# Expert stage of a GNN and MoE kernel: layer norm two groups ahead, top two right behind the logits, shared chunk in two output products

## The chip, the cores and the metric

The kernel runs on one core of a Trainium2 chip. The metric is the device time in microseconds, the median of several runs; the kernel before took 1399.97 us (three runs, 1399.8 to 1402.99).

Engines in the text: PE multiplies matrices (PEld is its weight load), DVE is the vector engine, ACT the scalar (activation) engine, POOL the GpSimd, SP issues the loads and stores. Each has a queue of its own that runs in order; they wait for each other through semaphores.

## The reference

10000 nodes with 512 features. A graph layer comes first (batch norm, mean over incoming edges, a convolution, linear attention over the first 64 nodes, batch norm, residual). The change is in the second layer, a mixture of experts on a layer-normed row:

```
y = layernorm(x)                                  # x: result of the graph layer
logits = y @ Wg + bg                              # 8 experts
weights, selected = top_k(logits, 2); weights = softmax(weights)
h  = relu(y @ W1[e] + b1[e])                      # 8 experts of 64 hidden units
out = sum_e comb[e] * (h[e] @ W2[e] + b2[e])      # comb: the two weights, else 0
hs = relu(y @ Ws1 + bs1)                          # shared expert, 64 hidden units
out = out + 0.5 * (hs @ Ws2 + bs2)
x = x + out
```

## The kernel before, in words

The kernel has stages one behind the other: scan and edges, `combine_nodes` (from 512 to 728 us of the span; it writes z, the graph layer's result before its second batch norm, to HBM) and `experts` (from 728 us to the end). The diff touches the last two.

**Groups.** `experts` works on 20 groups of 4 tiles of 128 rows (512 rows; the last group has two whole tiles and one of 16 rows, so there are 79 tiles). `in_fours` runs groups 0 to 3 unrolled, groups 4 to 15 as three turns of a hardware loop of four groups, and groups 16 to 19 unrolled. Each engine has a function `step(i, r)` with its work for group i, in the order in which it is written; that order and the semaphores are all that sets the sequence.

**Precision.** Each product of matrices is made in fp32r from a high and a low part of both operands: high x high, high x low, low x high, three matmuls for one.

**A group's way.** SP loads the group's rows of x and of z. POOL multiplies z by batch norm's scale (`scale`, L1603). DVE adds z to the rows (`add_z`, L1719), adds batch norm's shift (`add_shift`, L1728), takes the statistics (L1736) and aggregates them (L1743, L1746); POOL makes the reciprocal root (`rstd`, L1595), DVE the shift (L1753), ACT the normalised y (L1638). PE transposes y tile by tile into two banks (L1890); ACT copies that to `y_high` (L1647), DVE takes the rest, `y_low` (`low`, L1762). All of that is done for group i+1 within step i, before group i+1's matmuls.

**Hidden chunks.** PE makes five chunks of 128 hidden units by 512 rows, each 4 x 3 matmuls (L1899): the gate chunk (8 logits in partitions 0 to 7, the shared expert's 64 units in partitions 64 to 127) and four expert chunks. ACT takes the logits (L1671) and the shared units (L1675, L1678) from the gate chunk; PE transposes the logits back to rows (L1957); DVE finds the top two and their softmax (L1827 to L1851) with one exponential on ACT (L1682) and leaves the combination weights in `comb_in`; PE transposes these (L1965) and ACT copies them to partitions 0 to 31 of the shared chunk (L1686). For each expert chunk PE spreads its weights over the partitions (`spread`, L1915), ACT makes the relu (L1662), DVE the product of the two (`weigh`, L1811), ACT its high part (L1667), POOL its low part (L1628). The shared chunk's low part is POOL's too (L1619).

**Output.** For each tile of group i-1, in step i, PE adds 15 matmuls in one bank (L1936): five chunks (the shared one, `SH`, first) of three products. DVE adds the bank to the rows (L1773), and SP stores them (L1564). `rows` has four buffers, so the load of group i+2's rows waits for the store of group i-2 (L1546).

**Weights.** In `combine_nodes`, SP loads the experts' weights behind the first group's save (L1163 to L1173), ACT and DVE split them into high and low parts in the slack of later groups (L1271, L1348).

Of the kernel before, what the change touches and what calls it, by code (L numbers as in the profile page):

```python
# [1066 lines left out]
def combine_nodes(nc, scope, z, t, bank, ident, node_affine, attn_rows, bias_rows, bn2_rows, ew, gsum, zbuf):  # L1067
# [14 lines left out]
    w_in, w_out = sb("w_in", [P, DC, CH * P]), sb("w_out", [P, CH, D])  # L1082
    w_out_scale = sb("w_out_scale", [P, 1])
    iota_i = sb("iota_i", [P, GT, NE], I32)
# [34 lines left out]
    LOADS = NE + 10  # L1119
# [16 lines left out]
    def _(sp):  # L1136
# [24 lines left out]
        def load_experts():  # L1161
            for e in range(NE):
                sp.dma_start(w_in[:, :, e * F:(e + 1) * F],  # L1163
                             t["L0_ffn_W1"][e].rearrange("(c p) f -> p c f", p=P)).then_inc(e_loaded, 16)
            sp.dma_start(w_in[:, :, SH * P + HALF:CH * P],
                         t["L0_ffn_Ws1"].rearrange("(c p) f -> p c f", p=P)).then_inc(e_loaded, 16)
            sp.dma_start(w_out[:, 0:HC, :],
                         t["L0_ffn_W2"].rearrange("(c e) f d -> (e f) c d", e=2)).then_inc(e_loaded, 16)
            for k in range(2):
                sp.dma_start(w_out[k * NE:(k + 1) * NE, SH, :], t["L0_ffn_b2"]).then_inc(e_loaded, 16)  # L1170
            sp.dma_start(w_out[2 * NE:2 * NE + 1, SH, :],
                         t["L0_ffn_bs2"].rearrange("(a d) -> a d", a=1)).then_inc(e_loaded, 16)
            sp.dma_start(w_out[HALF:P, SH, :], t["L0_ffn_Ws2"]).then_inc(e_loaded, 16)  # L1173

# [30 lines left out]
    def _(pool):  # L1205
# [6 lines left out]
                                base=-2 * NE, pattern=[[0, 1]], channel_multiplier=1).then_inc(tables, 1)  # L1212
# [21 lines left out]
    def _(act):  # L1234
# [28 lines left out]
        def split_high(i):  # L1263
# [4 lines left out]
            if W_OUT <= i < W_OUT + CH:  # L1268
                k = i - W_OUT
                act.wait_ge(e_set, 3)  # L1270
                nc.scalar.activation(w_out_high[:, k, :], w_out[:, k, :], ACT.Copy).then_inc(out_high_ready, 1)  # L1271
# [21 lines left out]
    def _(dve):  # L1293
# [41 lines left out]
        def split_low(i):  # L1335
# [4 lines left out]
            if i == W_IN:  # L1340
                dve.wait_ge(e_loaded, 16 * LOADS)
                dve.wait_ge(tables, 3)
                nc.vector.tensor_scalar(w_out[:, SH, :], w_out[:, SH, :], w_out_scale[:, 0:1], None, ALU.mult
                                        ).then_inc(e_set, 1)
            if W_OUT < i <= W_OUT + CH:
                k = i - W_OUT - 1
                dve.wait_ge(out_high_ready, k + 1)
                nc.vector.tensor_tensor(w_out_low[:, k, :], w_out[:, k, :], w_out_high[:, k, :], ALU.subtract)  # L1348
# [122 lines left out]
def experts(nc, scope, z, t, bank, ident, bn2_rows, ew, zbuf, out):  # L1471
# [116 lines left out]
    def _(pool):  # L1588
# [19 lines left out]
        scale(1, 1)  # L1608

        def step(i, r):  # L1610
            s = r % 2
            width = sum(group_tiles(z, i))
            pool.wait_ge(shared_high, i + 1)

            pool.wait_ge(ln_rstd_ready, i + 1)
            pool.wait_ge(scaled, count_of(i + 1, len(group_tiles(z, i + 1))) if next_group(z, i, 1) else
                         count_of(i, z.LAST_T))
            wait_unless_first(pool, hid_low_ready, HC * i)
            nc.gpsimd.tensor_tensor(hid_low[HALF:P, s, SH, 0:width], shared_relu[HALF:P, 0:width],  # L1619
                                    hid_high[HALF:P, s, SH, 0:width], ALU.subtract).then_inc(shared_low, 1)  # L1620
            pool.wait_ge(shared_low, i + 1)
            if next_group(z, i, 2):
                scale(i + 2, s)
            if next_group(z, i, 1):
                rstd(i + 1)
            for c in range(HC):
# [7 lines left out]
    def _(act):  # L1634
        def layernorm(i, r):
            act.wait_ge(ln_ready, i + 1)
            for tile, n in enumerate(group_tiles(z, i)):
                nc.scalar.activation(y[0:n, tile, :], rows[0:n, r, tile, :], ACT.Identity,  # L1638
                                     bias=ln_shift[0:n, tile:tile + 1], scale=ln_rstd[0:n, tile:tile + 1]
                                     ).then_inc(y_ready, 1)  # L1640
# [10 lines left out]
        layernorm(0, 0)  # L1651
# [3 lines left out]
        def step(i, r):  # L1655
            s = r % 2
            width = sum(group_tiles(z, i))
            more = next_group(z, i, 1)
# [6 lines left out]
            def hidden_high(c):  # L1665
# [15 lines left out]
            nt = len(group_tiles(z, i))  # L1681
            nc.scalar.activation(ratio[:, 0:nt], gap[:, 0:nt], ACT.Exp).then_inc(ratio_ready, 1)  # L1682
            relu(0)
            relu(1)
            act.wait_ge(comb_transposed, i + 1)
            nc.scalar.activation(hid_high[0:COMB, s, SH, 0:width], gate_bank[0:COMB, 0:width], ACT.Copy  # L1686
                                 ).then_inc(comb_ready, 1)
            if more:
                layernorm(i + 1, (r + 1) % 4)
                high(i + 1, 1 - s, 0)  # L1690
            hidden_high(0)
            relu(2)
            if more:
                high(i + 1, 1 - s, 1)
            hidden_high(1)
            if more:
                high(i + 1, 1 - s, 2)
            hidden_high(2)
            if more:
                high(i + 1, 1 - s, 3)  # L1700
            relu(3)
# [5 lines left out]
    def _(dve):  # L1707
# [68 lines left out]
        for tile in range(GT + 2):  # L1776
            if tile < GT:
                add_z(0, 0, tile)
            if 0 < tile <= GT:
                add_shift(0, 0, tile - 1)  # L1780
            if tile > 1:
                last = statistics(0, 0, tile - 2)
        finish_statistics(0, o, last)
        shift(0)

        nc.vector.memset(zero3[:], 0.0)
        o.then(nc.vector.memset(comb_in[:], 0.0))
        nc.vector.memset(comb_in[:, :, 2 * NE:2 * NE + 1], 1.0)
        for s in range(2):
            nc.vector.tensor_copy(hid_high[0:HALF, s, SH, :], zero3[:])  # L1790
            nc.vector.tensor_copy(hid_low[0:HALF, s, SH, :], zero3[:])
        for tile in range(GT):
            low(0, 0, tile)
        BASE = o.n
        BY_STEP = 12

        def step(i, r):
# [3 lines left out]
            so = Order(dve, dve_order3, BASE + BY_STEP * i)  # L1801
            more = next_group(z, i, 1)
            after = (r + 1) % 4
# [10 lines left out]
            if more:  # L1814
                for tile in range(GT):
                    add_z(i + 1, after, tile)
                    if tile > 0:
                        add_shift(i + 1, after, tile - 1)
                    if tile > 1:
                        last = statistics(i + 1, after, tile - 2)  # L1820
            output(i - 1, (r - 1) % 4, 0)

            in_register(dve, i + 1)
# [26 lines left out]
            nc.vector.tensor_copy(comb_in[:, 0:nt, 0:NE], comb_high[:, 0:nt])  # L1850
            nc.vector.tensor_tensor(comb_in[:, 0:nt, NE:2 * NE], comb[:, 0:nt], comb_high[:, 0:nt],  # L1851
                                    ALU.subtract).then_inc(comb_in_ready, 1)
            if more:
                add_shift(i + 1, after, 3)
            output(i - 1, (r - 1) % 4, 1)
            if more:
                last = statistics(i + 1, after, 2)
                last = statistics(i + 1, after, 3) or last
                finish_statistics(i + 1, so, last)
                shift(i + 1)  # L1860
            output(i - 1, (r - 1) % 4, 2)
            weigh(0)
            if more:
                low(i + 1, 1 - s, 0)
            weigh(1)
            if more:
                low(i + 1, 1 - s, 1)
            output(i - 1, (r - 1) % 4, 3)
            weigh(2)
            if more:  # L1870
                low(i + 1, 1 - s, 2)
                low(i + 1, 1 - s, 3)
                assert so.n == BY_STEP, so.n
# [137 lines left out]
```

## Time and profile before

| | |
|---|---|
| median of 3 runs | 1399.97 us (1399.8 to 1402.99) |
| profiled execution | 1401.13 us, span 1399.4 us |
| busy in the span | PE 1223.2, DVE 919.7, POOL 667.4, ACT 637.2 us |
| group 1's start to the end | 611.85 us: PE 601.79, DVE 408.81, POOL 247.72, ACT 235.84 us |

The span is the profiler's record of one execution; the time around it (1.7 us) is launch and end. All positions in the text are microseconds from the span's start. "Busy" joins overlapping operations; matmuls overlap in the pipeline, so the time between two starts is less than the duration of one.

### The profile page before, as it was taken

The page shows a single profiled execution, that of the slowest core. Times are in us where ns is not written, and L with a number is a line of the kernel's source. Part 1 is how long each engine was busy: PE and PEld are TensorE (multiplying, and loading weights), DVE is VectorE, ACT ScalarE, POOL GpSimd, SP SyncE. Part 2 cuts the span into 40 slices and gives each one's busy share as a digit, 9 for nine tenths or more (in the row PEclk, how much of TensorE's full clock was granted, in tenths as well). Part 3 has the DMA queues.
Part 4 walks back from the last instruction along what each step waited for, and adds up shares of the span by engine and source line. Part 5 has one row for each costly group of instructions (what it writes and reads, how often), then busy time and mean ns, then how long its engine had stood idle before and what let it go on. Part 6 is the DMA issues. An engine that isn't in the chain of part 4 may idle for free. (4 is left out here: it accounts for less than half of the span.)

```text
span 1399.4 us, 16800 instructions
## 1 busy us (share of the span) xinstructions
PE 1223.2 (87%) x5394; PEld 844.0 (60%) x5394; DVE 919.7 (66%) x2351; ACT 637.2 (46%) x1029; POOL 667.4 (48%) x526
## 2 busy tenths in 40 slices
PE   5978799989998956777754899999999999999998
PEld 0312487777777811111113688888878877888886
DVE  7577577766667544676747766677677767666652
ACT  3363556555556514666532444344433333443431
POOL 5798266767767432233324444444444444444321
PEclk9999899999999979999985999999999999999999
DMA  9999378778877669999945022233322322222101
GB/s 346 325 335 346 94 148 146 149 138 145 151 141 135 88 155 306 329 332 334 325 148 190 31 90 91 91 109 105 118 90 97 113 91 90 90 90 83 72 35 46
DMA packets 119212, 221.78 MB, mean 158 GB/s; under 512 B 14704, under 2 KB 19852, under 8 KB 119134
## 3 DMA queue, kind: packets, MB, share of 16 engines
q1 hardware_dynamic: 101214, 178.75, 38.0%
q0 software_dynamic: 17920, 42.12, 17.0%
q8 instruction: 33, 0.54, 0.2%
q14 instruction: 45, 0.37, 0.1%
HBM read 137.12 MB, written 83.72 MB: 158 GB/s over the span
## 5 line engine op out<-in xcount | busy, mean ns | idle before, releaser
L1628 POOL TENSOR_TENSOR hid_low<-work,hid_high 128x512 fp32r<-128x512 f32 (+1 forms) x80 | 107.1, 1339 | 231.9 <-ACT hid_high L1667 231.9
L453 POOL DMA_INDIRECT gsum<-arena,scatter_at x80 | 129.1, 1614 | 93.1 <-DMA gsum<-arena,scatter_at 61.7
L1899 PE MATMUL bank<-y_high,w_in_high 128*128 128x512 f32 (+1 forms) x400 | 162.5, 406 | 1.4 <-DVE y_low L1762 1.4
L1936 PE MATMUL bank<-w_out_high,hid_high 128*128 128x512 f32 (+1 forms) x395 | 159.3, 403 | 0.7 <-issue 0.7
L1899 PE MATMUL bank<-y_high,w_in_low 128*128 128x512 f32 (+1 forms) x400 | 156.9, 392 | 0.0
L1899 PE MATMUL bank<-y_low,w_in_high 128*128 128x512 f32 (+1 forms) x400 | 156.8, 392 | 0.0
L1936 PE MATMUL bank<-w_out_high,hid_low 128*128 128x512 f32 (+1 forms) x395 | 156.1, 395 | 0.0
L1936 PE MATMUL bank<-w_out_low,hid_high 128*128 128x512 f32 (+1 forms) x395 | 155.7, 394 | 0.0
L1228 POOL TENSOR_TENSOR square_sum<-square_sum,z_square 128x512 f32<-128x512 f32 x39 | 59.9, 1536 | 139.9 <-ACT z_square L1260 139.9
L986 PE MATMUL bank<-w_low,sum_high 128*128 128x512 f32 x320 | 125.6, 392 | 0.0
L986 PE MATMUL bank<-w_high,sum_low 128*128 128x512 f32 x320 | 125.6, 392 | 0.0
L1418 PE MATMUL bank<-z_rows,ones 128*1 128x512 f32 (+1 forms) x158 | 82.9, 608 | 48.7 <-DVE z_rows L1327 47.1
L986 PE MATMUL bank<-w_high,sum_high 128*128 128x512 f32 x320 | 125.3, 391 | 0.3 <-DVE w_low L805 0.3
L1603 POOL TENSOR_TENSOR z_in<-z_in,bn_rows 128x512 f32<-128x512 f32 (+1 forms) x79 | 115.4, 1492 | 7.4 <-DMA z_in<-zbuf 5.4
L1773 DVE TENSOR_TENSOR rows<-rows,bank 128x512 f32<-128x512 f32 (+1 forms) x79 | 53.8, 681 | 87.0 <-PE bank L1936 87.0
L852 PE MATMUL bank<-ring,node_affine 128*1 128x512 f32 (+1 forms) x158 | 80.8, 659 | 33.3 <-POOL node_affine L404 33.3
L968 PE MATMUL bank<-same,h_high 128*128 128x256 f32 x320 | 84.3, 299 | 28.2 <-DVE h_low L722 28.2
L1662 ACT ACTIVATE work<-bank,b_hidden 128x512 f32<-128x512 f32 (+1 forms) x80 | 54.1, 678 | 115.1 <-PE bank L1899 114.0
L477 ACT ACTIVATE h_square<-ring,node_affine 128x512 f32<-128x512 f32 (+1 forms) x79 | 59.5, 807 | 81.4 <-DVE node_affine L584 71.7
L1315 DVE SCALAR_TENSOR_TENSOR sum_in<-sum_in,inv_deg,bank 128x512 f32<-128x512 f32 (+1 forms) x79 | 58.2, 737 | 57.5 <-PE bank L1412 57.5
L1728 DVE TENSOR_TENSOR rows<-rows,bn_rows 128x512 f32<-128x512 f32 (+1 forms) x79 | 94.2, 1192 | 0.0
L418 POOL DMA_INDIRECT ring<-in_x,src_col x80 | 80.7, 1008 | 23.5 <-issue 23.0
(257 smaller groups left out, 2743.0 us busy)
## 6 DMA issues: line engine op xcount, KB each, us to landing
gsum<-zeros SPq DMA_DIRECT2D x20, 1032.0 KB, 15.7
sum_in<-gsum SPq DMA_DIRECT2D x19, 1032.0 KB, 7.6
ring<-in_x SPq DMA_DIRECT2D x19, 1024.0 KB, 13.5
x_in<-in_x SPq DMA_DIRECT2D x19, 1024.0 KB, 9.9
zbuf<-z_rows SPq DMA_DIRECT2D x19, 1024.0 KB, 5.1
z_in<-zbuf SPq DMA_DIRECT2D x19, 1024.0 KB, 5.2
rows<-in_x SPq DMA_DIRECT2D x19, 1024.0 KB, 5.5
out<-rows SPq DMA_DIRECT2D x19, 1024.0 KB, 4.3
```

The lines of the kernel that those rows point to most:

```text
L418: nc.gpsimd.indirect_dma_start(edge_x[:, j % RING, b, :], None, x[:, :], bass.IndirectOffsetOnAxis(ap=src_col[:, 2 * j + b:2 * j + b + 1], ...
L453: nc.gpsimd.indirect_dma_start(gsum[:, :], bass.IndirectOffsetOnAxis(ap=scatter_at[:, j % 4, b:b + 1], axis=0), rows_out[:, j % 4, b, :], ...
L852: last = nc.tensor.matmul(x_bank[0:1, :], node_affine[0:n, a, 0:1], node_x[0:n, slot[J], k, :], start=(a == 0), stop=(a == z.FULL), skip_g ...
L968: last = nc.tensor.matmul(bank[2 * s + half][:, c % 2 * EDGES:(c % 2 + 1) * EDGES], part[:, s, a, c * P:(c + 1) * P], same[:, j % 3, a, :] ...
L986: last = nc.tensor.matmul(bank[4 + 2 * s + b][:], m[:, s, k, at], w[:, k, :], start=(k == 0 and m is sum_high and w is w_high), stop=(k == ...
L1228: nc.gpsimd.tensor_tensor(square_sum[0:n, :], square_sum[0:n, :], z_square[0:n, tile, :], ALU.add).then_inc(pool_summed, 1)
L1418: nc.tensor.matmul(x_bank[0:1, :], ones2[0:n, :], z_rows[0:n, i % AHEAD, tile, :], start=(i == 0 and tile == 0), stop=(i == NG - 1 and til ...
L1603: nc.gpsimd.tensor_tensor(z_in[0:n, s, tile, :], z_in[0:n, s, tile, :], bn2_rows[0:n, 0, :], ALU.mult).then_inc(scaled, 1)
L1628: nc.gpsimd.tensor_tensor(hid_low[:, s, c, 0:width], product[:, c % 2, 0:width], hid_high[:, s, c, 0:width], ALU.subtract).then_inc(hid_lo ...
L1728: nc.vector.tensor_tensor(rows[0:n, r, tile, :], rows[0:n, r, tile, :], bn2_rows[0:n, 1, :], ALU.add).then_inc(x1_ready, 1)
L1899: last = nc.tensor.matmul(psum[:, 0:width], w[:, k, c * P:(c + 1) * P], m[:, s, k, 0:width], start=(k == 0 and m is y_high and w is w_in_h ...
L1936: last = nc.tensor.matmul(out_bank[tile % 2][0:n, :], m[:, s, k, at], w[:, k, :], start=(k == order[0] and m is hid_high and w is w_out_high),
```

## The change

**Shared chunk in two products.** The shared chunk's partitions 0 to 63 are mostly empty (weights in 24 of them, a one for the bias). Now `hid_high` holds the shared units' high part in partitions 64 to 127 and their low part (made by DVE from ACT's two results) in 0 to 63; `hid_low` holds the combination weights in 0 to 31 (high, low, high, and two ones) and the shared units' high part again in 64 to 127. `w_out_high` holds Ws2's high part in both halves, `w_out_low` Ws2's low part in 64 to 127 and the high and low parts of the biases b2 and bs2 in the lower rows. Two products (hid_high x w_out_high, hid_low x w_out_low) give what three gave.

**Order.** Layer norm's sums and statistics are made two groups ahead (for i+2 in step i), y in two halves; the top two stands first in DVE's step; PE transposes y of group i+1 ahead of the first outputs and comb_in ahead of chunk 1; POOL's shared subtraction is gone; DVE makes group 1's layer norm ahead of the first step.

Cut to its core:

```diff
# combine_nodes: weights
-    w_in, w_out = sb("w_in", [P, DC, CH * P]), sb("w_out", [P, CH, D])
+    w_in, w_out = sb("w_in", [P, DC, CH * P]), sb("w_out", [P, CH + 1, D])
...
+            for k in range(3):
+                sp.dma_start(w_out[k * NE:(k + 1) * NE, SH, :], t["L0_ffn_b2"]).then_inc(e_loaded, 16)
             for k in range(2):
-                sp.dma_start(w_out[k * NE:(k + 1) * NE, SH, :], t["L0_ffn_b2"]).then_inc(e_loaded, 16)
...
+                sp.dma_start(w_out[3 * NE + k:3 * NE + k + 1, SH, :],
+                             t["L0_ffn_bs2"].rearrange("(a d) -> a d", a=1)).then_inc(e_loaded, 16)
             sp.dma_start(w_out[HALF:P, SH, :], t["L0_ffn_Ws2"]).then_inc(e_loaded, 16)
+            for k in range(2):
+                sp.dma_start(w_out[k * HALF:(k + 1) * HALF, CH, :], t["L0_ffn_Ws2"]).then_inc(e_loaded, 16)
...
# ACT
+                    nc.scalar.activation(w_out_high[:, SH, :], w_out[:, CH, :], ACT.Copy, scale=0.5
+                                         ).then_inc(out_high_ready, 1)
+                    nc.scalar.activation(w_out_low[:, SH, :], w_out[:, SH, :], ACT.Copy).then_inc(out_high_ready, 1)
# DVE
+                    o.then(nc.vector.tensor_scalar(takes_high[:], takes_low[:], -1.0, 1.0, ALU.mult, ALU.add))
+                    nc.vector.tensor_scalar(w_out[:, CH, :], w_out_low[:, SH, :], takes_high[:, 0:1], None, ALU.mult)
+                    o.then(nc.vector.tensor_tensor(w_out[:, SH, :], w_out[:, SH, :], w_out_low[:, SH, :],
+                                                   ALU.subtract))
+                    nc.vector.scalar_tensor_tensor(w_out_low[:, SH, :], w_out[:, SH, :], takes_low[:, 0:1],
+                                                   w_out[:, CH, :], ALU.mult, ALU.add)
...
# experts, POOL: the step
+            if next_group(z, i, 2):
+                scale(i + 2, s)
+            hidden_low(0)
+            hidden_low(1)
+            if next_group(z, i, 2):
+                rstd(i + 2)
+            hidden_low(2)
+            hidden_low(3)
...
# ACT: the step, behind logits_T and shared_relu
+            nc.scalar.activation(hid_low[HALF:P, s, SH, 0:width], shared_relu[HALF:P, 0:width], ACT.Copy)
             nc.scalar.activation(hid_high[HALF:P, s, SH, 0:width], shared_relu[HALF:P, 0:width], ACT.Copy
                                  ).then_inc(shared_high, 1)
+            relu(0)
+            if isinstance(i, int) and i == 0:
+                layernorm(1, 1, (0, 1))
+            if more:
+                high(i + 1, 1 - s, 0)
+                high(i + 1, 1 - s, 1)
             act.wait_ge(gap_ready, i + 1)
             nc.scalar.activation(ratio[:, 0:nt], gap[:, 0:nt], ACT.Exp).then_inc(ratio_ready, 1)
+            if more:
+                layernorm(i + 1, (r + 1) % 4, (2, 3))
             act.wait_ge(comb_transposed, i + 1)
+            nc.scalar.activation(hid_low[0:COMB, s, SH, 0:width], gate_bank[0:COMB, 0:width], ACT.Copy
                                  ).then_inc(comb_ready, 1)
             if more:
+                high(i + 1, 1 - s, 2)
+            relu(1)
             hidden_high(0)
             if more:
                 high(i + 1, 1 - s, 3)
+            relu(2)
+            hidden_high(1)
+            hidden_high(2)
+            if next_group(z, i, 2):
+                layernorm(i + 2, (r + 2) % 4, (0, 1))
             relu(3)
             hidden_high(3)
...
# DVE: before the first step normalise(0), memsets, lows of group 0, normalise(1); the step:
+            dve.wait_ge(shared_high, i + 1)
+            nc.vector.tensor_tensor(hid_high[0:HALF, s, SH, 0:width], shared_relu[HALF:P, 0:width],
+                                    hid_high[HALF:P, s, SH, 0:width], ALU.subtract).then_inc(shared_low, 1)
...
+            lows(0)
+            output(i - 1, (r - 1) % 4, 0)
+            lows(1)
             output(i - 1, (r - 1) % 4, 1)
+            if two_more:
+                for tile in range(GT):
+                    add_z(i + 2, later, tile)
+            weigh(0)
+            lows(2)
+            if two_more:
+                add_shift(i + 2, later, 0)
+                add_shift(i + 2, later, 1)
             output(i - 1, (r - 1) % 4, 2)
+            lows(3)
+            if two_more:
+                add_shift(i + 2, later, 2)
+                last = statistics(i + 2, later, 0)
+                last = statistics(i + 2, later, 1) or last
             weigh(1)
+            if two_more:
+                add_shift(i + 2, later, 3)
+                last = statistics(i + 2, later, 2) or last
+                last = statistics(i + 2, later, 3) or last
+                finish_statistics(i + 2, so, last)
             output(i - 1, (r - 1) % 4, 3)
             weigh(2)
+            if two_more:
+                shift(i + 2)
             weigh(3)
...
# PE: output's products, then the step
+                    if k == SH:
+                        pairs = ((hid_high, w_out_high), (hid_low, w_out_low))
+                    else:
+                        pairs = ((hid_high, w_out_high), (hid_high, w_out_low), (hid_low, w_out_high))
...
             hidden(i, s, SH, gate_bank, gate_done)
+            expert_chunk(i, s, 0)
...
             last.then_inc(logits_back, 1)
+            transposes(0, 1)
+            output(i - 1, 1 - s, 0)
             output(i - 1, 1 - s, 1)
...
             last.then_inc(comb_transposed, 1)
+            transposes(2)
+            expert_chunk(i, s, 1)
+            spread(i, s, 0)
             output(i - 1, 1 - s, 2)
+            transposes(3)
             expert_chunk(i, s, 2)
             spread(i, s, 1)
             output(i - 1, 1 - s, 3)
             spread(i, s, 2)
             expert_chunk(i, s, 3)
             spread(i, s, 3)
```

## Rows read from the trace of the kernel before

**Rows 1.** The page's 40 slices of 35 us: PE's busy share in tenths.

```profile
PE   5978799989998956777754899999999999999998
```

**Rows 2.** Stretches: busy PE, PEld, DVE, ACT, POOL; clock, DMA share, GB/s.

```profile
787.55:1399.40 611.85, 601.79 (x2835) 486.38 (x2834) 408.81 (x1019) 235.84 (x391) 247.72 (x181) 1.00 0.25 88
1074.97:1106.51 31.54, 31.54 (x149) 25.60 (x149) 22.61 (x55) 12.80 (x22) 13.69 (x10) 1.00 0.29 100
```

**Rows 3.** Chain of waits in a normal group (start us, us, what).

```profile
1074.97 2.79 PE bank L1899 x12
1077.75 3.49 PE bank L1936 x15
1081.25 0.34 PE bank L1957 x4
1081.59 2.98 PE bank L1899 x12
...
1106.51 2.79 PE bank L1899 x12
```

**Rows 4.** The same chain: starts of groups 8, 9, 12 and, after it, 13.

```profile
1008.24 2.80 PE bank L1899 x12
...
1043.45 2.79 PE bank L1899 x12
...
1138.02 2.80 PE bank L1899 x12
...
1171.92 2.79 PE bank L1899 x12
```

**Rows 5.** Timeline at the loop's turns: DVE, PE, ACT, POOL.

```profile
1012.28 1.30 DVE L1719 TENSOR_TENSOR rows<-rows,z_in 128x512 f32<-128x512 f32 x2 [2.82 <-issue]
1013.49 1.78 DVE L1728 TENSOR_TENSOR rows<-rows,bn_rows 128x512 f32<-128x512 f32 x1
...
1026.53 0.66 PE L1965 MATMUL bank<-ident,comb_in 128*128 128x128 f32 x4 [2.42 <-DVE comb_in L1851]
...
1011.07 0.68 ACT L1671 ACTIVATE logits_T<-bank,b_hidden 8x512 f32<-8x512 f32 x1 [0.94 <-PE bank L1899]
...
1013.36 1.36 POOL L1619 TENSOR_TENSOR hid_low<-shared_relu,hid_high 64x512 fp32r<-64x512 f32 x1 [1.86 <-ACT hid_high L1678]
```

**Rows 6.** DVE's timeline: top two's first and last, an add alone.

```profile
764.74 0.39 DVE L1827 MAX8 top<-bank 128x8 f32<-128x8 f32 x4 [2.20 <-PE bank L1957]
...
772.17 0.18 DVE L1851 TENSOR_TENSOR comb_in<-comb,comb_high 128x32 f32<-128x32 f32 x1
...
1023.21 0.38 DVE L1827 MAX8 top<-bank 128x8 f32<-128x8 f32 x4
...
1026.29 0.18 DVE L1851 TENSOR_TENSOR comb_in<-comb,comb_high 128x32 f32<-128x32 f32 x1
...
1079.03 0.68 DVE L1719 TENSOR_TENSOR rows<-rows,z_in 128x512 f32<-128x512 f32 x1
...
1084.24 0.67 DVE L1773 TENSOR_TENSOR rows<-rows,bank 128x512 f32<-128x512 f32 x1
```

**Rows 7.** DMA issues in one group: median us to landing (last number).

```profile
out<-rows SPq DMA_DIRECT2D x2, 1024.0 KB, 4.3
rows<-in_x SPq DMA_DIRECT2D x1, 1024.0 KB, 5.6
```

**Rows 8.** Timeline at the expert stage's start: casts, first y_low.

```profile
751.26 1.05 ACT L1647 ACTIVATE y_high<-bank 128x512 fp32r<-128x512 f32 x2
751.28 1.48 DVE L1790 CAST hid_high<-zero 64x512 fp32r<-64x512 f32 x1
...
753.02 1.27 DVE L1762 TENSOR_TENSOR y_low<-bank,y_high 128x512 fp32r<-128x512 f32 x2
```

**Rows 9.** Stage before: stretch of 40 us, and one weight load's issue.

```profile
600.00:640.00 40.00, 30.88 (x84) 7.41 (x83) 28.89 (x57) 25.98 (x42) 12.41 (x8) 1.00 0.97 329
...
L1173 SPq DMA_DIRECT2D w_out<-in_L_ffn_Ws x1: 482/482/482, 546.6 to 546.6; - x1
```

More of the change, by code:

```diff
@@ L1608, in _ @@
         scale(1, 1)
+        rstd(1)
         def step(i, r):
@@ L1612, in step, with hidden_low @@
             width = sum(group_tiles(z, i))
[L1613 to L1626, printed above, removed]
+            def hidden_low(c):
                 pool.wait_ge(hid_high_ready, HC * i + c + 1)
@@ L1634, in _, with layernorm @@
     def _(act):
-        def layernorm(i, r):
+        def layernorm(i, r, tiles):
             act.wait_ge(ln_ready, i + 1)
[L1637 to L1640, printed above, removed]
+            for tile in tiles:
+                if tile < len(group_tiles(z, i)):
+                    n = group_tiles(z, i)[tile]
+                    nc.scalar.activation(y[0:n, tile, :], rows[0:n, r, tile, :], ACT.Identity,
+                                         bias=ln_shift[0:n, tile:tile + 1], scale=ln_rstd[0:n, tile:tile + 1]
+                                         ).then_inc(y_ready, 1)
         def high(i, s, tile):
@@ L1774, in output, with normalise @@
                                             out_bank[tile % 2][0:n, :], ALU.add).then_inc(out_ready, 1)
[L1776 to L1784, printed above, removed]
+        def normalise(i, r, order):
+            for tile in range(GT + 2):
+                if tile < GT:
+                    add_z(i, r, tile)
+                if 0 < tile <= GT:
+                    add_shift(i, r, tile - 1)
+                if tile > 1:
+                    last = statistics(i, r, tile - 2)
+            finish_statistics(i, order, last)
+            shift(i)
+        normalise(0, 0, o)
         nc.vector.memset(zero3[:], 0.0)
         o.then(nc.vector.memset(comb_in[:], 0.0))
-        nc.vector.memset(comb_in[:, :, 2 * NE:2 * NE + 1], 1.0)
+        nc.vector.memset(comb_in[:, :, 3 * NE:3 * NE + 2], 1.0)
         for s in range(2):
-            nc.vector.tensor_copy(hid_high[0:HALF, s, SH, :], zero3[:])
             nc.vector.tensor_copy(hid_low[0:HALF, s, SH, :], zero3[:])
@@ L1800, in step @@
             nt = len(group_tiles(z, i))
-            so = Order(dve, dve_order3, BASE + BY_STEP * i)
+            last_group = isinstance(i, int) and i == NG - 1
+            so = Order(dve, dve_order3, BASE + (TOP + FINISH) * i - (FINISH if last_group else 0))
             more = next_group(z, i, 1)
-            after = (r + 1) % 4
+            two_more = next_group(z, i, 2)
+            later = (r + 2) % 4
             def weigh(c):
@@ L1812, in weigh, with lows @@
                                         spread_bank[:, 0:width], ALU.mult).then_inc(product_ready, 1)
[L1814 to L1821, printed above, removed]
+            def lows(*tiles):
+                if more:
+                    for tile in tiles:
+                        low(i + 1, 1 - s, tile)
+            dve.wait_ge(shared_high, i + 1)
+            nc.vector.tensor_tensor(hid_high[0:HALF, s, SH, 0:width], shared_relu[HALF:P, 0:width],
+                                    hid_high[HALF:P, s, SH, 0:width], ALU.subtract).then_inc(shared_low, 1)
             in_register(dve, i + 1)
@@ L1947, in step, with transposes @@
             tiles = group_tiles(z, i)
+            def transposes(*which):
+                if more:
+                    for tile in which:
+                        y_transposes(i + 1, tile)
             pe.wait_ge(y_low_ready, count_of(i, len(tiles)))
             hidden(i, s, SH, gate_bank, gate_done)
-            output(i - 1, 1 - s, 0)
+            expert_chunk(i, s, 0)
             in_register(pe, i + 1)
```

79 lines of the change are left out of this document (27 added, 52 removed).

## The prediction

> **What bounds the kernel now.** I read the page's slices first [rows 1]: in the second half of the span, the expert stage, PE stands at 9 in nearly every one. The table by stretches comes next [rows 2]: from group 1 to the end (611.85 us) PE is busy 601.8, DVE 408.8, ACT 235.8, POOL 247.7, at a granted clock of 1.00 and a DMA share of 0.25, so data movement does not bound this stage; one undisturbed group (31.54 us) has PE busy all of it, DVE 22.6.
>
> A busy row is not a price. One output matmul is shown with some 0.4 us, but the chain of waits shows 15 of them in 3.49 us, which is 0.2327 us each, and 12 of a hidden chunk in 2.79 [rows 3]. The chain walks down PE with no gap through a whole group. Adding its pieces (hidden: 4 x 2.79 and 2.98; outputs 4 x 3.49; spreads 4 x 0.23; transposes 0.34, 0.44 and 4 x 0.44) gives 31.5, the distance of two group starts, 1074.97 to 1106.51 [rows 3]. So a matmul taken out of PE's queue is worth its full 0.2327.
>
> Two groups are longer. Group 8 goes from 1008.24 to 1043.45 (35.21) and group 12 from 1138.02 to 1171.92 (33.90) [rows 4]: 3.67 and 2.36 more than 31.54, 6.0 together. Both are the first of a turn of the loop of four groups. There DVE stands still (2.82 us in group 8) with no releaser ("issue"), then its adds for the next group's layer norm start together with POOL's scaling and alternate with it, and the top two that is queued behind them comes too late: in group 8 PE waits 2.42 for comb_in [rows 5], and a shorter wait for y follows. I count the distance of the group starts, which holds every small loss.
>
> **The change, part by part.** *Shared chunk in two products:* each of 79 output tiles loses one of its 15 matmuls: 79 x 0.2327 = 18.4 us, all on the path. The price elsewhere per group: ACT gets one more copy (0.6, as for y_high's below), DVE gets the subtraction of the shared chunk (0.68 for a 128x512 one) and POOL loses it (1.36) [rows 5, 6]. Busy sums become DVE about 23.3, ACT 13.4, POOL 12.3 in a group of 31.54 - 4 x 0.233 = 30.6 us. None is near the bound by its sum; only by its order can one be.
>
> *Order in a group.* I laid the new queues out against PE's pieces, from the start of the gate chunk (t = 0). Gate chunk to 2.8, chunk 0 to 5.6, logits back 5.9, two y transposes 6.8, outputs 0 and 1 (3.26 each) to 13.4, comb transposes 13.8, y transpose 14.25, chunk 1 17.1, spread 0 17.3, output 2 20.6, y transpose 21.0, chunk 2 23.8, spread 1 24.0, output 3 27.3, spread 2 27.5, chunk 3 30.3, spread 3 30.6. Four places where it could stand:
> (a) logits: ACT needs 2 x 0.68 after 3.0, so 4.4, against 5.6.
> (b) comb transposes at 13.4: ACT's two copies end at 5.65, DVE's subtraction at 6.3 to 7.4 (POOL has begun to scale at about 4), then top two and weights. That chain ran 3.2 us with POOL still (1023.21 to 1026.47) and 7.6 with POOL scaling beside it (764.74 to 772.35) [rows 6]. Here POOL's four tiles (5.4 to 6.7) have already run 3 us when it starts, so I take 5: ready at 12.1, 1.3 early. Full contention gives 15.0, 1.6 late.
> (c) spread 3 at 30.3 needs the product of chunk 2: spread 1's result at 24.2, then on DVE a product 0.65, one add 0.6, two statistics 1.2, aggregate and epsilon 0.7, an output add 0.6, the product 0.65: 28.6, and 30.0 if POOL's 1.3 us subtraction blocks one of them. 0.3 to 1.7 early.
> (d) add_z(i+2) at 14.5 needs the rows loaded. SP issues that load when the store of group i-2 has landed: last output add at 28.3 of the group before, store 4.3, load 5.6 [rows 7], so about 8 to 9 here; 5 early. It was a whole group early before. SP's order is unchanged, and load_z behind it keeps a group of room.
> So a steady group costs 0 beyond PE's pieces; the cover is 1 us or so at (b) and (c).
>
> *Turn of the loop.* The 2.8 us of DVE now fall after product 3 (about 2.0), so to 4.8, ahead of the 5.65 at which DVE is first needed, and the layer norm's adds stand behind the top two. The 6.0 goes. What is late next is unknown: ACT and POOL turn too, hidden before under waits of 0.94 and 1.9 us [rows 5], and both now follow on with nearly no idle time. Bounds: 0 (no price) to DVE's 2.8 on each; at 2.8, two turns eat up to 4 of the 6. I take the full 6.0, since before neither shows any.
>
> *Start.* Two casts into hid_high's lower half go. They stood ahead of the first y_low: DVE's third of four casts runs 751.28 to 752.76, stretched by POOL's tiles, y_high is there at 751.8, y_low starts at 753.02 [rows 8]. 1.2 us gained at most; PE's first chunk starts at 756.0 for 757.19.
> Group 0 then works differently. The layer norm of group 1 (12 tile operations, aggregates: 8.1 us, 12 x 0.6 start to start and 0.7) stands ahead of step 0: 756.0 to 764.0, pow 1.0 on POOL, shift 765.2. DVE's subtraction then meets POOL's scaling of group 2: 767, chain 6.3, comb_in at 773.3 (772.36 before). Behind it DVE has 12.9 us of queue up to the fourth product (4 lows, 8 adds and 4 statistics at 0.6, 4 products at 0.65, 0.7 for the aggregates) and up to 1.5 of contention: group 1 at 786.2 to 787.8, for 787.55 before. Net with the casts: -0.4, between -2.5 and +2.
>
> *Weights, in the stage before.* SP issues 4 more loads (0.48 each for the two of 128 KB [rows 9], about 1.6 in all) ahead of save(1) and the loads behind it, and moves 0.28 MB. That stage, unlike this one, is bound by DMA, at a share of 0.97 and 329 GB/s: 0.28 MB is 0.85 us. +0.9; below 0 nothing argues for, above it SP's 1.6. DVE's three more operations on 128x512 (about 1.8) and ACT's one fall once in a stage with DVE busy 28.9 of 40 us and loads three groups ahead: 0, at most 1.8. POOL's three tiny ones fall before its first data.
>
> *Sum:* -18.4 - 6.0 - 0.4 + 0.9 = -23.9. The profiled execution took 1401.13 (span 1399.4 and 1.7 around it), so 1377.2; the median shown is 1.16 lower: 1376.0.
>
> **Where the Trainium skill would have me differ.** Rows: 0.2327 us from matmul to matmul [rows 3]. The Trainium skill, "TensorE: Matmul & The Clock Gate", Back-to-back issue gap, gives about 131 ns for a sustained stream of weight load and 512-column matmul; by that the removed ones would be worth 10.3 us. The row is of this very loop, so it decides.
> Rows: DVE operations with both inputs in SBUF take 0.68 alone and 1.78 beside POOL; the one whose second input is in PSUM keeps its 0.67 at 1084.24 while POOL scales [rows 5, 6]. The Trainium skill, "SBUF — State Buffer", Who interferes with whom, says the later of the two engines blocks for the other's whole instruction. It speaks against moving the subtraction to DVE and the top two to where POOL scales; as a mechanism it is the first rival.
>
> **Rivals.**
> *A, the top two under POOL's scaling.* For: 7.6 us in group 0 [rows 6]. Against: POOL has a 3 us start, and the chain needs 3.2 without it. If it is 1 us late at (b) in 18 groups, 18 come back: 1394.
> *B, DVE becomes the bound (the other side).* Place: its queue from the add of output 1 (13.6) to product 2, for which spread 3 waits at 30.3. Its operations add up to 12.3 us (2 output adds, 4 + 4 layer norm adds, 2 lows, 4 statistics, 3 products, 0.7), so 25.9 without waits. Price: each of the 8 adds of two SBUF operands that falls on a POOL operation takes 1.78 for 0.68. With six of them blocked, as it was in group 8 [rows 5], 32.6, so 2.3 late in each of 18 groups: 41.4 less 23.9, 1417. It decides at 1.33 us a group (23.9/18), that is from the fifth or sixth blocked add. For: the adds did alternate with POOL in group 8. Against: POOL's scaling is then over since about 11, and only two or three of its subtractions fall into the stretch.
> *C, the turn of the loop moves to another engine.* ACT or POOL shows its own standstill: 4 to 6 come back: 1381.
>
> **Chances.** Forecast 0.52, its own range 1372.5 to 1380; C 0.22; A 0.17; B 0.09. Range: low end by a gain at the start (-2.5) and free loads, 1372; high end over C and into A, 1391. Within 0.3% (about 4.2 us, what a measurement can tell from no change) lies only a part of A and B: 0.04. Faster 0.89, slower 0.07.
>
> **What would show it.** Right: group starts 30.6 apart, also at groups 8 and 12; outputs as 14 matmuls in 3.26; PE idle under 1 us from group 1 on; group 1 starting near 788. Comb transposes waiting for comb_in in every group is A, spreads or gate chunk waiting for DVE is B, waits of 1 to 3 us only at the two turns is C. Rows late for add_z, with DVE idle on a DMA, would refute (d). Wrong in the sum if the expert stage starts more than 2 us later than 728.

## The result, and the profile after

The changed kernel takes 1383.88 us (median of 4, 1380.21 to 1388.29) beside 1401.48 us for the kernel before: a ratio of 0.9877, 95% interval 0.9854 to 0.9901. It is 1.2% faster where I had forecast 1.7% (1376.0, range 1372 to 1391). The profiled execution took 1383.59 us, its span is 1381.8 us, 17.6 less than before.

From group 1 on, the steady part is what the prediction laid out. The table by stretches (us; busy PE, PEld, DVE, ACT, POOL; granted clock, DMA share, GB/s), from group 1 to the end and for group 8, answers [rows 2]:

```profile
794.91:1381.80 586.89, 581.99 (x2756) 472.38 (x2755) 387.66 (x1040) 247.76 (x411) 214.27 (x162) 1.00 0.25 90
1008.88:1039.45 30.57, 30.57 (x146) 24.85 (x145) 21.69 (x57) 13.47 (x23) 12.05 (x10) 1.00 0.28 102
```

A group takes 30.57 us for 31.54 and PE is busy in all of it. Its chain of waits answers [rows 3, 4]; group 8, the first of a turn, is no longer than the others:

```profile
1008.88 5.58 PE bank L1941 x24
1014.46 0.34 PE bank L2009 x4
1014.80 1.02 PE bank L1932 x8
1015.82 6.53 PE bank L1982 x28
1022.35 0.44 PE bank L2017 x4
...
1039.45 5.58 PE bank L1941 x24
```

Two output tiles are now 28 matmuls in 6.53 us, 0.233 each as before. DVE's timeline in that group shows why PE never waits, and what became of [rows 5]:

```profile
1014.31 1.11 DVE L1853 TENSOR_TENSOR hid_high<-shared_relu,hid_high 64x512 fp32r<-64x512 f32 x1 [3.98 <-ACT hid_high L1703]
1015.34 0.38 DVE L1859 MAX8 top<-bank 128x8 f32<-128x8 f32 x4
...
1019.70 0.18 DVE L1884 TENSOR_TENSOR comb_in<-comb,comb_high 128x32 f32<-128x32 f32 x1
...
1036.85 0.68 DVE L1844 TENSOR_TENSOR work<-work,bank 128x512 f32<-128x512 f32 x1
```

comb_in is there at 1019.88, 2.5 us before PE's transposes at 1022.35; product 2 is there at 1037.5, 1.7 us before spread 3 at 1039.22. The standstill at the turn is gone from view: DVE is idle there too (3.98 us ahead of its subtraction), but that idle time ends with ACT's hid_high, not with "issue".

The span's 17.6 us, from the stretches between the same events in both traces:

| stretch | before | after | difference | predicted |
|---|---|---|---|---|
| to the start of combine_nodes | 511.98 | 514.89 | +2.9 | 0 |
| combine_nodes | 216.00 | 218.86 | +2.9 | +0.9 |
| experts, to the first gate chunk | 29.21 | 28.14 | -1.1 | -1.2 |
| group 0 | 30.36 | 33.02 | +2.7 | +0.8 |
| group 1 to the end | 611.85 | 586.89 | -25.0 | -24.4 |

So the gain from group 1 on came as forecast, and the four lines ahead of it came to +7.4 us where I had put +0.5. The expert stage started at 733.75, 5.8 us later than 728: the sign that the prediction had named for an error in its sum.

### The profile page after: what moved, and what is told of

It reads as the page before. It is cut to its first block and busy times, and to the rows that moved or that the text cites. A ratio compares the mean times of both kernels' runs of the same rounds, so it can differ in the third digit from the quotient of the medians.

```text
span 1381.8 us, 16656 instructions
## 1 busy us (share of the span) xinstructions
PE 1210.8 (88%) x5315; PEld 835.5 (60%) x5315; DVE 906.0 (66%) x2392; ACT 650.6 (47%) x1050; POOL 633.9 (46%) x509
## 5 line engine op out<-in xcount | busy, mean ns | idle before, releaser
L1982 PE MATMUL bank<-w_out_low,hid_high 128*128 128x512 f32 (+1 forms) x316 | 124.9, 395 | 0.0
L1982 PE MATMUL bank<-w_out_high,hid_low 128*128 128x512 f32 (+1 forms) x316 | 124.8, 395 | 0.0
L1626 POOL TENSOR_TENSOR z_in<-z_in,bn_rows 128x512 f32<-128x512 f32 (+1 forms) x79 | 109.2, 1417 | 5.4 <-DMA z_in<-zbuf 5.4
L968 PE MATMUL bank<-same,h_high 128*128 128x256 f32 x320 | 87.5, 307 | 26.6 <-DVE h_low L722 26.5
L1844 DVE TENSOR_TENSOR work<-work,bank 128x512 f32<-128x512 f32 (+1 forms) x80 | 53.8, 673 | 77.2 <-ACT work L1686 50.0
L1691 ACT ACTIVATE hid_high<-work 128x512 fp32r<-128x512 f32 (+1 forms) x80 | 49.8, 622 | 94.3 <-DVE work L1844 94.3
```

The costliest lines, as they stand in the source:

```text
L968: last = nc.tensor.matmul(bank[2 * s + half][:, c % 2 * EDGES:(c % 2 + 1) * EDGES], part[:, s, a, c * P:(c + 1) * P], same[:, j % 3, a, :] ...
L1626: nc.gpsimd.tensor_tensor(z_in[0:n, s, tile, :], z_in[0:n, s, tile, :], bn2_rows[0:n, 0, :], ALU.mult).then_inc(scaled, 1)
L1982: last = nc.tensor.matmul(out_bank[tile % 2][0:n, :], m[:, s, k, at], w[:, k, :], start=(k == SH and m is hid_high), stop=(k == order[-1] ...
```

## The experiments

**The two halves alone.** The first kernel has the two products in the old order: on DVE

```diff
             output(i - 1, (r - 1) % 4, 0)
+            dve.wait_ge(shared_high, i + 1)
+            nc.vector.tensor_tensor(hid_high[0:HALF, s, SH, 0:width], shared_relu[HALF:P, 0:width],
+                                    hid_high[HALF:P, s, SH, 0:width], ALU.subtract).then_inc(shared_low, 1)
             in_register(dve, i + 1)
```

and POOL's subtraction with its waits removed, all loops otherwise in the order of before.

> The kernel before with the shared chunk in two products (weights, ACT's copy, DVE's subtraction right ahead of the top two, POOL's gone), and every queue otherwise in the order of before. Theory (the gain is the removed matmul, the order only takes away the turn's loss): 79 x 0.2327 = 18.4 us less from group 1 on, about 1.1 less at the start (two casts gone), 2.5 to 2.9 more in the stage before; the two turns still lose 6.0. In all -17 against before, some 1384.5. Rival (the new order is needed for the gain): the subtraction takes 0.7 to 1.8 us ahead of the top two and the group is shorter, so comb_in and y come after PE wants them in every group; at 0.5 us a group 9 come back: 1393, with the waits of PE for comb_in and y in every group.

Measured: 1411.98 us beside 1395.17, ratio 1.0115 (1.0096 to 1.0134). **Slower than before, by more than either theory allowed.** Groups start 32.8 to 33.2 apart, 34.8 at the turns. PE's waits from 790 to 1340 us (us in total, times, longest), as far as the trace names them:

```profile
PE bank L1908 <- ACT y L1652: 16.9, 15, 1.4
PE bank L1987 <- DVE comb_in L1869: 14.9, 16, 2.4
```

A group of 31.54 less its four matmuls would be 30.6; at 32.87 it loses 2.3 us for 0.93 saved. DVE and POOL in one of these groups show where it begins:

```profile
1045.54 1.29 DVE L1734 TENSOR_TENSOR rows<-rows,z_in 128x512 f32<-128x512 f32 x2
1046.74 1.80 DVE L1743 TENSOR_TENSOR rows<-rows,bn_rows 128x512 f32<-128x512 f32 x1
1048.46 1.79 DVE L1734 TENSOR_TENSOR rows<-rows,z_in 128x512 f32<-128x512 f32 x1
1050.17 1.77 DVE L1743 TENSOR_TENSOR rows<-rows,bn_rows 128x512 f32<-128x512 f32 x1
...
1046.37 1.63 POOL L1642 TENSOR_TENSOR hid_low<-work,hid_high 128x512 fp32r<-128x512 f32 x1 [2.73 <-ACT hid_high L1681]
1047.94 6.86 POOL L1626 TENSOR_TENSOR z_in<-z_in,bn_rows 128x512 f32<-128x512 f32 x4
```

Nothing makes POOL wait between hid_low and its scaling any more: the scaling starts 3.7 us behind the gate chunk's start, for 6.7 in the kernel before. That is exactly onto DVE's adds. Four of them take 1.8 for 0.7 us, where in a normal group of the kernel before two do, and comb_in is 2.0 us later.

The other half: the new order, with a third product of zeros for the shared chunk.

```diff
-                        pairs = ((hid_high, w_out_high), (hid_low, w_out_low))
+                        pairs = ((hid_high, w_out_high), (hid_low, w_out_low), (hid_low, None))  # None: zeros
```

> The changed kernel with a third product for the shared chunk in every output tile, with a weight of zeros, so the order is the new one and PE has the matmuls of before. Theory: each of 79 costs its 0.2327 again, group starts 31.5 apart, none longer at the turns: 18.4 more than the changed kernel, 1402.3, no faster than before, as the turns' 6 us are eaten by group 0 (2.7) and the stage before (2.9). Rival (another engine's queue sets the new group's 30.57): then the matmuls are partly hidden and it comes back under 1396.

Measured: 1395.92 beside 1395.17, ratio 1.0002 (0.9988 to 1.0015): no difference from before, as the theory had it. (The theory's 1402.3 was for a chip on which before takes 1401.5; on this one it takes 1395.2.) Groups start 31.44 apart, also at the turns, and PE waits for no other engine from group 1 on. The matmul is worth 0.87 us a group here, since 30.57 is without it.

So one half costs 1.2%, the other gives nothing, and together they give 1.2%. The stretch from group 1 to the end, from the four profiles, shows where:

| | old order | new order |
|---|---|---|
| three products | 611.9 us | 604.2 us |
| two products | 629.6 us | 586.9 us |

The order by itself is worth 7.6 us there, 6.2 of them in the two groups at the turns. The run with three products is no faster all the same, because its group 0 takes 34.6 us for 30.4 and its stage before 220.4 us for 216.0; 2.8 of the 4.4 in that stage fall into group 14, where this run still prepares the weights for two products. The removed matmuls are worth 17.3 us in the new order and cost 17.7 in the old one.

**What costs in the old order.** One wait put back:

```diff
+            pool.wait_ge(shared_high, i + 1)
             if next_group(z, i, 2):
                 scale(i + 2, s)
```

> The kernel with two products in the old order (group starts 32.85 apart), with one wait more: POOL starts to scale only when the shared units' high part is there, as its own subtraction made it do before. Theory (without POOL's subtraction its scaling moves 2 to 3 us forward onto DVE's adds, six of which take 1.8 for 0.7): part of the loss goes, group starts 31.3 to 32.2 apart, 10 to 25 us faster than with two products alone. Rival (the subtraction on DVE and the shorter group are the whole of it): 32.85 stays.

Measured: 1409.44 beside 1402.74, ratio 1.0053 (1.0034 to 1.0072); groups 31.99 to 32.3 apart, 33.3 at the turns. POOL's early start was 0.8 of the 2.3 us a group, and a wait for comb_in is named only in two groups. What is left is y (PE's waits from 850 to 1340 us):

```profile
PE bank L1909 <- ACT y L1653: 15.9, 14, 1.4
PE bank L1988 <- DVE comb_in L1870: 2.2, 2, 1.1
```

Group 9 of the kernel before (first matmul of its gate chunk at 1043.30) and of this one (1050.15) show why:

```profile
1057.43 0.19 DVE L1851 TENSOR_TENSOR comb_in<-comb,comb_high 128x32 f32<-128x32 f32 x1
1062.02 2.93 ACT L1638 ACTIVATE y<-rows,ln_shift,ln_rstd 128x512 f32<-128x512 f32 x4 [1.51 <-DVE ln_shift L1753]
1063.31 0.60 PE L1890 MATMUL bank<-ident,y 128*128 128x128 f32 x4
```

```profile
1055.80 5.94 POOL L1626 TENSOR_TENSOR z_in<-z_in,bn_rows 128x512 f32<-128x512 f32 x4 [1.89 <-ACT hid_high L1694]
1060.55 1.74 DVE L1839 TENSOR_TENSOR hid_high<-shared_relu,hid_high 64x512 fp32r<-64x512 f32 x1
1065.37 0.18 DVE L1870 TENSOR_TENSOR comb_in<-comb,comb_high 128x32 f32<-128x32 f32 x1
1069.95 2.93 ACT L1653 ACTIVATE y<-rows,ln_shift,ln_rstd 128x512 f32<-128x512 f32 x4 [3.00 <-DVE ln_shift L1769]
1070.82 0.66 PE L1909 MATMUL bank<-ident,y 128*128 128x128 f32 x4 [1.08 <-ACT y L1653]
```

The subtraction, itself held up to 1.74 us by POOL's scaling, stands in the queue ahead of the top two: comb_in comes 1.1 us later in the group (15.2 for 14.1), and y with it (19.8 for 18.7). In the kernel before, the first of y's four tiles was there 0.5 us before PE came to it. Now PE would come 0.7 us sooner (three outputs of one matmul less) and finds it 1.3 us late. comb_in had 1.5 us of room and just meets its transposes.

Then the top two ahead of the adds, the layer norm still one group ahead:

> Two products, and on DVE the subtraction and the top two ahead of the next group's adds; the layer norm still one group ahead, PE's order that of before. Theory (both halves of the order are needed): comb_in is no longer late, but the adds and statistics end some 4 us later, so the first y transpose waits for y in every group: 32 to 34 apart, with PE waiting for y and not for comb_in. Rival (the top two's place is what counts): 30.6 to 31.5 apart.

Measured: 1461.01 in one run beside 1402.74; groups 33.6 to 36.6 apart, more than the 32 to 34 expected. PE's only wait from 850 to 1340 us is for y, as the theory had it:

```profile
PE bank L1908 <- ACT y L1652: 39.5, 14, 3.1
```

2.8 us each, and the first transposes behind such a wait take twice their time (four in 1.11 us for 0.60), so more is lost than the wait: 3.0 to 6.0 us a group. The top two's new place without the layer norm's is worse than leaving both where they were.

**How wide the cover is.** One, then three more subtractions on DVE right ahead of the top two (results unused):

```diff
+            for k in range(1):    # and range(3)
+                nc.vector.tensor_tensor(probe[HALF:P, k, 0:width], shared_relu[HALF:P, 0:width],
+                                        hid_high[HALF:P, s, SH, 0:width], ALU.subtract)
```

> The changed kernel with one more subtraction of the shared chunk on DVE in each group, right ahead of the top two. Theory: 0.6 to 1.7 us inside a cover of 2.5, so group starts stay 30.57 apart and the time stays at 1384. Rival (DVE ahead of the top two is on the path): 0.6 to 1.7 in each of 19 groups, 1395 to 1416.

Measured: group starts stay 30.57 apart from group 1 on. (The time, 1390.65 in one run, is longer by other stages: combine_nodes starts at 518.2 in this profile.)

> The changed kernel with three more subtractions of the shared chunk on DVE in each group, right ahead of the top two, their results unused. The trace of the changed kernel shows comb_in ready 2.5 us before PE's transposes of it. Theory (cover of 2.5, each blocked operation up to 1.7 while POOL scales): 3 x 0.6 alone fits, 3 blocked take 4 to 5 us, so PE waits 1 to 2.5 us a group for comb_in: 15 to 45 us slower, 1400 to 1429. Rival (the cover absorbs it, POOL finishes sooner than DVE is delayed): within 5 us of the changed kernel.

Measured: 1400.89 beside 1395.17, ratio 1.0026 (1.0013 to 1.0039); groups 31.3 to 31.8 apart. The three take 3.99 us, blocked by POOL, and PE waits for comb_in:

```profile
1054.78 3.99 DVE L1857 TENSOR_TENSOR probe<-shared_relu,hid_high 64x512 f32<-64x512 f32 x3
...
1062.20 0.66 PE L2021 MATMUL bank<-ident,comb_in 128*128 128x128 f32 x4 [0.53 <-DVE comb_in L1888]
```

So the mechanism of the prediction's rival A is real, and begins some 2.5 us further on than this kernel stands. At about 1 us a group it takes back 16.9 us from group 1 to the end (603.8 for 586.9), near the 18 of A's sum; group 0 becomes 5.9 us longer too.

**The stage before.** In the changed kernel the saves of combine_nodes come every 9.4 to 9.6 us, but 12.03 in group 14, where DVE has its new operations on w_out:

```profile
676.47 0.49 DVE L1367 TENSOR_SCALAR w_out<-w_out_low,takes_high 128x512 f32<-128x512 f32 x1
676.87 0.69 DVE L1368 TENSOR_TENSOR w_out<-w_out,w_out_low 128x512 f32<-128x512 f32 x1
677.59 1.63 DVE L1370 SCALAR_TENSOR_TENSOR w_out_low<-w_out,takes_low 128x512 fp32r<-128x512 f32 x1
...
680.54 3.55 PE L1441 MATMUL bank<-z_rows,ones 128*1 128x512 f32 x4 [2.24 <-DVE z_rows L1341]
...
687.05 0.75 DVE L1329 SCALAR_TENSOR_TENSOR sum_in<-sum_in,inv_deg,bank 128x512 f32<-128x512 f32 x1 [3.63 <-PE bank L1435]
```

PE waits 2.24 us for DVE, then DVE 3.63 for PE, where it waited 2.74 before. Spread over groups 14, 16 and 17:

```diff
-                    nc.vector.tensor_scalar(w_out[:, CH, :], w_out_low[:, SH, :], takes_high[:, 0:1], None, ALU.mult)
+                    o.count(nc.vector.tensor_scalar(w_out[:, CH, :], ...))
+            if i == W_OUT + CH + 2:     # the subtraction
...
+            if i == W_OUT + CH + 3:     # the last one
...
```

> The changed kernel with DVE's three operations on w_out of the stage before spread over groups 14, 16 and 17, nothing else. Read from the trace, save to save. Theory (DVE's queue is on the loop that sets the stage): the group of 12.0 us falls to 9.6, 16 and 17 rise by about 0.2 each, the stage is 2 us shorter than the changed kernel's 218.9. Rival (bound by DMA, the 2.4 came from the loads): nothing changes.

Measured, from the trace: group 14 takes 9.58, groups 16 and 17 0.22 and 0.23 more, the stage 215.5 us (218.86 and 217.95 in two profiles of the changed kernel). One run took 1378.39.

> The changed kernel with two loads on the stage before, their results unused: 2 MB more loaded behind group 5's loads, and four statistics of 128x512 more on DVE behind group 8. Read save to save against the changed kernel's 9.6. Theory (DVE, PE and ACT set the stage's pace, DMA's share of 0.97 does not): the four cost 2.0 to 2.4 that never come back; the 2 MB cost 0 to 2, as the loads are three groups ahead and later ones catch up. Rival (DMA sets the pace, as I had predicted): the 2 MB cost 2 MB at 329 GB/s, 6.4 us, and the four nothing.

Measured, save to save: the interval of the 2 MB is 10.15 for 9.58, 0.6 us and not 6.4; that of the four statistics (2.46 us of DVE) is 10.65 for 9.37, 1.3 us, which do not come back. The stretch of the 2 MB, first in the changed kernel and then here (columns as above), and the only wait of DVE for a load behind it:

```profile
591.00:619.00 28.00, 21.90 (x60) 5.22 (x58) 19.66 (x39) 17.68 (x28) 8.74 (x6) 1.00 0.98 329
594.00:622.00 28.00, 21.01 (x58) 5.14 (x58) 19.19 (x38) 17.03 (x27) 7.89 (x6) 1.00 1.04 376
614.59 0.17 DVE L1322 TENSOR_SCALAR inv_deg<-sum_in 128x4 f32<-128x4 f32 x1 [0.47 <-DMA sum_in<-gsum]
```

At a share of 0.98 the transfers could still be faster by 47 GB/s, and the loads, issued three groups ahead, covered most of the rest. So a DMA share of 0.97 does not make this stage DMA's, though the one late load shows that it is not far from it. DVE's work counts, but about 1.2 us in a group are hidden, so the cost is below the 2.0 to 2.4 expected.

**Group 0.**

```diff
+            if first:                    # i == 0
+                expert_chunk(i, s, 1)
             transposes(0, 1)
...
             transposes(2)
-            expert_chunk(i, s, 1)
+            if not first:
+                expert_chunk(i, s, 1)
```

> The changed kernel with chunk 1 of group 0 ahead of the y transposes on PE, nothing else. Theory: DVE's first product no longer waits 2.9 us for spread 0 behind chunk 1, so from the first gate chunk to group 1's start it takes 30.1 for 33.0 us. Rival: DVE's queue and POOL's scaling set group 0, and it takes 32 to 33.

Measured: 29.5 us from the first gate chunk (756.26) to group 1's (785.78), for 33.0 and 35.5 in two profiles of the changed kernel; the run took 1374.44. In the changed kernel chunk 1 stood behind the wait for comb_in and ran at first at half speed, and DVE idled for its spread:

```profile
779.87 0.78 PE L1941 MATMUL bank<-y_high,w_in_high 128*128 128x512 f32 x1
...
784.66 0.69 DVE L1844 TENSOR_TENSOR work<-work,bank 128x512 f32<-128x512 f32 x1 [2.87 <-PE bank L1957]
```

**Both mends.**

> The changed kernel with two mends: the three operations of DVE on w_out of group 14 of the stage before spread over groups 14, 16 and 17, and in group 0 of the expert stage chunk 1 on PE ahead of the y transposes instead of behind comb_in. Theory: 2 us less in the stage before (the loop of DVE, PE and ACT sets that stage, so operations of DVE cost time there, but 0.2 when alone in a group), 2.5 to 3 less in group 0, since spread 0 and the product behind it no longer wait for chunk 1 at the low clock: 4.5 in all, 1379.5. Rival (the stage before is bound by DMA at its share of 0.97, group 0 by DVE's queue): no change, 1384.

Measured: 1371.11 beside 1395.17, ratio 0.9817 (0.9801 to 0.9834), below the changed kernel's intervals. That is more than the 4.5 us expected: by the profiles, the stage before takes 215.8 us (2.2 to 3.1 less) and group 0 31.0 (2.1 to 4.6 less). This is the best version.

**The changed kernel again.**

> The changed kernel once more, so that it shares a chip and its runs of before with the two beside it. Theory: ratio 0.985 to 0.990 to the runs of before, group starts 30.57 apart; the start of combine_nodes, whose stages ahead are unchanged, anywhere between 505 and 518 us as in the ten profiles so far, so the 2.9 us by which it was late in the first profile are no part of the change. Rival (the new tensors slow the stages ahead): it starts later than in before's profile by 2 to 3 us again.

Measured: 1381.96 beside 1402.74, ratio 0.9863 (0.984 to 0.9886). combine_nodes starts at 511.49, earlier than in before's profile. The other stretches against before: combine_nodes +2.0, to the first gate chunk -1.1, group 0 +5.2, group 1 to the end -24.9. Over the thirteen profiles, whose code up to there is the same, it starts between 505.3 and 518.2.

## Why the prediction was right or wrong, point by point

- **The matmul's price and PE as the bound:** right. -25.0 from group 1 on for -24.4. The price by start to start held; the 131 ns of the Trainium skill ("TensorE: Matmul & The Clock Gate", Back-to-back issue gap) did not, at 233.
- **The order's four places:** right, with more room than given at (b): 2.5 us early for 1.3; (c) 1.7 for 0.3 to 1.7; (d) add_z starts 14.1 us into the group and waits for nothing. Rivals A and B did not come; A's mechanism was shown with three added operations. B's sum took six blocked adds from group 8 of the kernel before; its trace has four at 1.78 or 1.79 us and one at 1.18.
- **Turn of the loop:** right. Groups 8 and 12 take 30.57; rival C did not come.
- **What I did not see:** I priced the order at the turns' 6 us and the products at 18.4, as if each stood alone, and wrote the same into the expectation for the products alone. They don't. In the old order the margins of comb_in and y were smaller than the time that the products' new DVE work and POOL's earlier start take. For this change the sum came out right because both were in: in the new order the products are worth 17.3 us and the order 7.6 (18.4 and 6.0 in the sum).
- **The stage before:** wrong step: "That stage, unlike this one, is bound by DMA", and with it 0 for DVE's three more operations and +0.85 for the loads. The loads' lateness was made good within three groups (three intervals between saves take 36.97 us for 37.0 before); DVE's operations, one of them blocked to 1.63, cost 2.45. I had the share of 0.97 [rows 9] and did not ask who waits for a load; from 600 to 700 us of before's trace DVE's only wait is for PE (27.4 us in all, 10 times), none is for the sums that the loads bring. The stage's +2.9 for +0.9; the 0.4 beyond DVE's share lies behind the last save and is not in the second profile.
- **Group 0:** wrong term: I let DVE's 12.9 us run on behind comb_in without a wait. comb_in itself was no later than forecast (16.3 us after the gate chunk for 17.3), but product 0 waits 2.87 us for spread 0 behind chunk 1, which ran slowly after PE's idle time, 4.11 us for 2.79. +2.7 for +0.8. The same kernel's second profile has +5.2. DVE and POOL start their work there within 0.2 us of the same places up to product 1; the difference is chunk 3 behind PE's wait for product 1, 4.97 us at a granted clock of 0.53 for 2.80 at 1.00 (rows in the last section). The sum had no term for a lower clock in group 0. From logits to logits the kernels with this start take 30.9 to 33.4, the kernel before 29.5.
- **The start:** -1.1 for -1.2. **Ahead of combine_nodes:** +2.9 in the first profile is within what unchanged code varies by; it is no effect of the change, as the second profile starts 0.5 us earlier than before's, and it makes up more than a third of the distance to my figure.
- **The range:** the forecast's own range was 1372.5 to 1380, and 1383.88 lies above it. It is inside 1372 to 1391 only by the room given to C and A, and neither came: what filled it were the stage before, group 0 and a late start, none of them a rival. That the stated range held is in part luck.

## What to carry to other kernels

When an operation leaves an engine's queue, whatever stood behind it starts sooner: look what it will then collide with, here POOL's scaling with DVE's adds, 0.8 us a group where the whole change brings 1.0. A change that saves on the bound engine can lose where the margins of the other engines' results are smaller than what it adds ahead of them, and gain its full price where they are not; price it together with the order, by the margin left at each wait. And before calling a stage bound by DMA at a busy share near 1, see whether anything waits for a load, and put 2 MB more on it.

## What the runs showed of the hardware

- DVE stands still 2.59 and 2.82 us at the hardware loop's two inner turns, with no releaser in the trace. In both stretches the trace has one transfer of instructions, of 8 KB (at 1010.20 and at 1139.66); whether DVE waited for it is not shown. In the new order whatever standstill there is lies ahead of a wait and costs nothing: groups 8 and 12 take 30.57 like the others.
- DVE operations with two inputs in SBUF are held up by POOL's to 1.8 us for 0.7, in chains: three adds in a row at 1.77 to 1.80 beside POOL's scaling in the kernel with the products alone. The Trainium skill, "SBUF — State Buffer", Who interferes with whom, says that a DVE instruction with two SBUF inputs contends with a GpSimd instruction that reads SBUF, and that the order of issue decides which of the two blocks; the traces agree, with DVE's adds at 1.8 for 0.7 and POOL's tiles at 1.7 for 1.3 in the same stretch.
- PE ran at the lower clock behind some waits. In the changed kernel's group 0 it waited 3.32 us for comb_in, the granted clock was 0.50 (the 1.2 GHz level) behind that, and 1.00 (2.4 GHz) again from 784.39; the matmuls took 0.63 us for 0.39. In the kernel with the top two moved alone it was 0.50 behind a wait of 2.75 us for y, and 1.00 in the 6 us ahead of it. So a wait on PE can cost more than its length. It need not: in the changed kernel's first profile chunk 3 of group 0 follows a wait of 3.28 us at 1.00 and takes 2.80 us, and in the second profile it follows a wait of the same 3.28 us at 0.53 and takes 4.97. The tables by stretches (columns as above), first of the changed kernel:

```profile
778.24:782.57 4.33, 4.33 (x14) 3.76 (x15) 3.55 (x6) 1.18 (x2) 0.00 (x0) 0.50 0.00 0
784.39:787.60 3.21, 3.21 (x17) 2.69 (x16) 2.94 (x4) 1.77 (x3) 1.51 (x1) 1.00 0.62 239
791.79:794.59 2.80, 2.80 (x14) 2.09 (x13) 2.43 (x9) 0.32 (x2) 2.09 (x2) 1.00 0.00 0
```

of its second profile:

```profile
787.93:792.90 4.97, 4.97 (x14) 3.87 (x13) 2.29 (x9) 2.15 (x3) 3.49 (x3) 0.53 0.00 0
```

and of the kernel with the top two moved alone:

```profile
1096.90:1099.00 2.10, 2.04 (x7) 1.84 (x8) 0.36 (x1) 2.10 (x5) 0.00 (x0) 0.50 0.00 0
```

- The stages ahead of combine_nodes vary by 13 us between profiles of the same code (505.3 to 518.2); a change of 1% at the end of this kernel is read from stretches, not from one run. A transfer share near 1 is no limit by itself: at 0.98 this kernel moved 329 GB/s, and 376 with 2 MB more.
